# Graph attention projections: score vectors folded into the weights, and the table stored in groups

## The edit

gat_conv no longer calls project_rows. It forms W a_src and W a_dst on DVE (head by head) and puts them behind the weights, so that one product of 128 + 2 x heads columns (136 in the first call, 130 in the second) gives rows and scores. The rows are turned straight from their buffer without being staged, and the transposes of group i + 1 are issued ahead of the product of group i. DVE copies rows and scores out of PSUM with six copies a group, and SP stores both for each group, in 20 transfers instead of 2.

```diff
-def gat_conv(nc, sem, m, tag, prepare, weight, a_src, a_dst, heads):
-    def finish(dve, product, at):
-        dve.tensor_copy(m.own[:, at, :], product)
-
-    project_rows(nc, sem, m, tag + "w", prepare, weight[:, :], finish)
-    s_tab, s_a = sem(tag + "_table"), sem(tag + "_source_scores")
+def gat_conv(nc, sem, m, tag, rows, weight, a_src, a_dst, heads):
+
+
+    B, W2, groups = 5, D + 2 * heads, NT // 5
+    s_tr, s_trc, s_wide = sem(tag + "_turned"), sem(tag + "_turned_copied"), sem(tag + "_weights_widened")
+    s_mm, s_out, s_tab = sem(tag + "_product"), sem(tag + "_rows_made"), sem(tag + "_table")
+    turned = [m.ps_t, m.ps_k]
     own_score = m.own_score[:, :, 0:heads]
-    with nc.Block() as block:
-        @block.sync
-        def _(sp):
-            rows = m.table_g.rearrange("(t p) d -> p t d", p=P)
-            sp.dma_start(rows[:, :, 0:D], m.own[:, :, :]).then_inc(s_tab, 16)
-            sp.wait_ge(s_a, 1)
-            sp.dma_start(rows[:, :, D:D + 4], m.a_s[:, :, :]).then_inc(s_tab, 16)
-            sp.wait_ge(s_tab, 32)
-
-        @block.vector
-        def _(dve):
-            products = m.sums[:, 0:NT * D].rearrange("p (t d) -> p t d", t=NT)
-            for a, to in ((a_src, m.a_s), (a_dst, m.a_d)):
-                dve.tensor_tensor(products, m.own[:, :, :], a[:, :].unsqueeze(1).broadcast_to([P, NT, D]), ALU.mult)
+    with ExitStack() as ctx:
+        rows_t = ctx.enter_context(nc.sbuf_tensor(tag + "_t", [P, 2, B, P], F32))
+        wide = ctx.enter_context(nc.sbuf_tensor(tag + "_wide", [P, W2], F32))
+        products = ctx.enter_context(nc.sbuf_tensor(tag + "_products", [P, 2, D], F32))
+        with nc.Block() as block:
+            @block.sync
+            def _(sp):
+                table = m.table_g.rearrange("(t p) d -> p t d", p=P)
+                for i in range(groups):
+                    at = slice(i * B, (i + 1) * B)
+                    sp.wait_ge(s_out, i + 1)
+                    sp.dma_start(table[:, at, 0:D], m.own[:, at, :]).then_inc(s_tab, 16)
+                    sp.dma_start(table[:, at, D:D + 4], m.a_s[:, at, :]).then_inc(s_tab, 16)
+                sp.wait_ge(s_tab, 32 * groups)
+
+            @block.tensor
+            def _(pe):
+                def turn(i):
+                    for b in range(B):
+                        last = pe.transpose(turned[i % 2][:, b // 3, (b % 3) * P:(b % 3 + 1) * P], rows[:, i * B + b, :],
+                                            m.ident[:, :])
+                    last.then_inc(s_tr, 1)
+
+                turn(0)
+                for i in range(groups):
+                    k = i % 2
+                    if i + 1 < groups:
+                        turn(i + 1)
+                    pe.wait_ge(s_trc, i + 1)
+                    if i == 0:
+                        pe.wait_ge(s_wide, 1)
+                    after(pe, s_out, i - 1)
+                    for b in range(B):
+                        last = pe.matmul(m.ps_o[:, k, b // 3, (b % 3) * W2:(b % 3 + 1) * W2], rows_t[:, k, b, :], wide[:, :],
+                                         start=True, stop=True)
+                    last.then_inc(s_mm, 1)
+
+            @block.scalar
+            def _(act):
+                for i in range(groups):
+                    k = i % 2
+                    act.wait_ge(s_tr, i + 1)
+                    after(act, s_mm, i - 1)
+                    act.copy(rows_t[:, k, 0:3, :], turned[k][:, 0, 0:3 * P].rearrange("p (b n) -> p b n", b=3))
+                    act.copy(rows_t[:, k, 3:5, :], turned[k][:, 1, 0:2 * P].rearrange("p (b n) -> p b n", b=2)).then_inc(s_trc, 1)
+
+            @block.vector
+            def _(dve):
+                dve.tensor_copy(wide[:, 0:D], weight[:, :])
+                for n, a in enumerate((a_src, a_dst)):
+                    dve.tensor_tensor(products[:, n, :], weight[:, :], a[:, :], ALU.mult)
+                dve.tensor_scalar(m.loop_off[:, :], m.has_loop[:, :], BIG, -BIG, ALU.mult, ALU.add)
                 dve.drain()
-                dve.tensor_reduce(to[:, :, 0:heads], heads_of(products, heads), AX, ALU.add)
-                dve.drain().then_inc(s_a, 1)
-            top, rest = m.top[:, :, 0:heads], m.top[:, :, 4:4 + heads]
-            split_in_three(dve, [m.a_d_parts[:, :, k * heads:(k + 1) * heads] for k in range(3)], m.a_d[:, :, 0:heads], rest)
-            dve.tensor_tensor(top, m.a_s[:, :, 0:heads], m.a_d[:, :, 0:heads], ALU.add)
-            dve.tensor_scalar(m.loop_off[:, :], m.has_loop[:, :], BIG, -BIG, ALU.mult, ALU.add)
-            dve.drain()
-            dve.scalar_tensor_tensor(own_score, top, 0.2, top, ALU.mult, ALU.max)
-            dve.drain()
-            dve.tensor_tensor(own_score, own_score, m.has_loop[:, :].unsqueeze(2).broadcast_to([P, NT, heads]), ALU.mult)
-            dve.drain()
-            dve.tensor_tensor(own_score, own_score, m.loop_off[:, :].unsqueeze(2).broadcast_to([P, NT, heads]), ALU.add)
+                dve.tensor_reduce(wide[:, D:W2].rearrange("p (n h) -> p n h", n=2),
+                                  products[:, :, :].rearrange("p n (h c) -> p n h c", h=heads), AX, ALU.add)
+                dve.drain().then_inc(s_wide, 1)
+                for i in range(groups):
+                    dve.wait_ge(s_mm, i + 1)
+                    for bank, n in ((0, 3), (1, 2)):
+                        at = slice(i * B + 3 * bank, i * B + 3 * bank + n)
+                        made = m.ps_o[:, i % 2, bank, 0:n * W2].rearrange("p (b w) -> p b w", b=n)
+                        dve.tensor_copy(m.own[:, at, :], made[:, :, 0:D])
+                        dve.tensor_copy(m.a_s[:, at, 0:heads], made[:, :, D:D + heads])
+                        dve.tensor_copy(m.a_d[:, at, 0:heads], made[:, :, D + heads:W2])
+                    dve.drain().then_inc(s_out, 1)
+                top, rest = m.top[:, :, 0:heads], m.top[:, :, 4:4 + heads]
+                split_in_three(dve, [m.a_d_parts[:, :, k * heads:(k + 1) * heads] for k in range(3)], m.a_d[:, :, 0:heads], rest)
+                dve.tensor_tensor(top, m.a_s[:, :, 0:heads], m.a_d[:, :, 0:heads], ALU.add)
+                dve.drain()
+                dve.scalar_tensor_tensor(own_score, top, 0.2, top, ALU.mult, ALU.max)
+                dve.drain()
+                dve.tensor_tensor(own_score, own_score, m.has_loop[:, :].unsqueeze(2).broadcast_to([P, NT, heads]), ALU.mult)
+                dve.drain()
+                dve.tensor_tensor(own_score, own_score, m.loop_off[:, :].unsqueeze(2).broadcast_to([P, NT, heads]), ALU.add)
...
-                gat_conv(nc, sem, m, "g1", prepare_x, m.w_g1, m.a_src1, m.a_dst1, 4)
+                gat_conv(nc, sem, m, "g1", m.X, m.w_g1, m.a_src1, m.a_dst1, 4)
...
-                gat_conv(nc, sem, m, "g2", prepare_h, m.w_g2, m.a_src2, m.a_dst2, 1)
+                gat_conv(nc, sem, m, "g2", m.own, m.w_g2, m.a_src2, m.a_dst2, 1)
```

More of the change, by code:

```diff
@@ L2478, in gat_layer @@
 def gat_layer(nc, m):
[L2479 to L2483, removed]
     def rows_of_sums(dve, acc, heads, bias):
```

## What the kernel has to compute

```python
def _gat_conv(x, src, dst, W, a_src, a_dst, bias, heads, ch, concat):
    h = (x @ W).reshape(n, heads, ch)
    alpha_s = jnp.einsum('nhc,hc->nh', h, a_src)
    alpha_d = jnp.einsum('nhc,hc->nh', h, a_dst)
    e = jax.nn.leaky_relu(alpha_s[src] + alpha_d[dst], NEG_SLOPE)
    ...                                  # softmax of e over the edges of one dst
    out = jax.ops.segment_sum(h[src] * alpha[:, :, None], dst, num_segments=n)
    ...
h = _gat_conv(x, src, dst, W1, a_src1, a_dst1, b1, HEADS, HID, concat=True)     # 4 heads of 32
h = jax.nn.elu(h)
out = _gat_conv(h, src, dst, W2, a_src2, a_dst2, b2, 1, OUT_DIM, concat=False)  # 1 head of 128
```

## Where the time went without the edit

| | |
|---|---|
| median of 3 runs | 8971.96 us |
| the profiled execution's own time | 8983.9 us |
| its span in the trace | 8982.4 us |
| busy: PE, DVE, POOL, ACT | 74%, 56%, 48%, 35% |
| mean granted TensorE clock | 0.719 |
| gat_conv, first call: staging begins, last score written | 5179.13, 5243.77 us |
| gat_conv, second call: staging begins, last score written | 6423.69, 6489.31 us |

### Profiler output for the unedited kernel

One profiled execution on the slowest core, in us unless ns is written; L12 is line 12 of the kernel. 1 busy time (PEld: TensorE's weight loads), 2 busy tenths in 40 slices (PEclk: granted clock), 3 DMA queues, 4 the chain that ended last, 5 costly groups with the idle time before them and its releaser, 6 DMA issues. The chain is left out here.

```text
span 8982.4 us, 152361 instructions
## 1 busy us (share of the span) xinstructions
PE 6684.9 (74%) x40123; PEld 5145.7 (57%) x40123; DVE 5006.0 (56%) x17909; ACT 3105.0 (35%) x8333; POOL 4321.3 (48%) x4382
## 2 busy tenths in 40 slices
PE   6347777599552999999999957766367776677775
PEld 4247777577441666666666646555255554277775
DVE  3557777566645444444444456666655555644444
ACT  1035544488321000000000046666266664133332
POOL 0367777477765000000000147777177775077775
PEclk9556656799775999999999955555555555866555
DMA  3679888433100555555555522222322223222223
GB/s 105 91 190 282 279 279 278 107 87 86 39 1 28 187 188 191 187 187 186 191 188 188 179 50 55 54 53 54 37 54 54 54 54 46 118 52 52 52 52 51
DMA packets 611629, 1048.13 MB, mean 117 GB/s; under 512 B 197092, under 2 KB 440404, under 8 KB 575954
## 3 DMA queue, kind: packets, MB, share of 16 engines
q1 hardware_dynamic: 412834, 743.13, 26.0%
q0 software_dynamic: 151584, 282.98, 13.9%
q10 hardware_dynamic: 46480, 13.69, 1.0%
HBM read 851.64 MB, written 187.79 MB: 116 GB/s over the span
## 5 line engine op out<-in xcount | busy, mean ns | idle before, releaser
L1877 PE MATMUL ps_o<-hop_parts,hop_adj 128*128 128x384 bf16 x12985 | 2153.9, 326 | 159.4 <-ACT hop_parts L1903 159.4
L1877 PEld LDWEIGHTS ps_o<-hop_parts,hop_adj 128*128 128x128 bf16 x12985 | 1271.0, 98 | 1002.1 <-issue 157.1
L1910 POOL TENSOR_TENSOR a_d<-hop_norm,minus_half 128x1 f32<-128x1 f32 x49 | 44.4, 907 | 2264.6 <-DVE hop_norm L1959 2264.6
L2134 POOL DMA_INDIRECT g2p_got<-table_g,src_idx x832 | 820.0, 986 | 428.4 <-issue 221.5
L1521 POOL DMA_INDIRECT r_got<-table_r,rel_idx x832 | 809.2, 973 | 431.4 <-issue 213.3
L2134 POOL DMA_INDIRECT g1p_got<-table_g,src_idx x832 | 817.1, 982 | 320.6 <-issue 234.9
L797 POOL DMA_INDIRECT adj_dram<-t_val,t_idx x782 | 827.7, 1058 | 295.8 <-issue 252.7
L1125 POOL DMA_INDIRECT a_got<-table_vq,src_idx x832 | 804.0, 966 | 338.7 <-issue 237.4
L1009 ACT COPY g1w_t<-ps_t 128x512 f32<-128x512 f32 x5 | 2.9, 585 | 2280.5 <-PE ps_t L993 2280.5
L2285 DVE TENSOR_TENSOR gat_sums<-gat_sums,ps_o 128x132 f32 (+1 forms) x1560 | 454.2, 291 | 381.3 <-issue 374.7
L2177 PE MATMUL ps_o<-g2p_weighted,g2p_hot 128*128 128x129 f32 x1664 | 497.9, 454 | 150.4 <-DVEq L2313 130.1
(11 more groups left out here) (520 smaller groups left out, 14007.9 us busy)
## 6 DMA issues: line engine op xcount, KB each, us to landing
hop_adj<-adj_dram SPq DMA_DIRECT2D x265, 1568.0 KB, 6.8
adj_dram<-zeros SPq DMA_DIRECT2D x53, 1568.0 KB
acc<-key_dram SPq DMA_DIRECT2D x208, 256.0 KB, 4.4
rows_dram<-a_got SPq DMA_DIRECT2D x208, 256.0 KB, 4.4
v_rows<-rows_dram SPq DMA_DIRECT2D x208, 256.0 KB
table_r<-rel_o SPq DMA_DIRECT2D x50, 512.0 KB, 2.6
a_got<-table_vq,src_idx POOLq DMA_INDIRECT x832
g1p_got<-table_g,src_idx POOLq DMA_INDIRECT x832
```

The lines of the kernel that those rows point to most:

```text
L1877: last = pe.matmul(bank(at), adj[slot][:, s * P:(s + 1) * P], rows(hop, s), start=(s == 0), stop=(s == TILES - 1 and extra))
L2134: pool.indirect_dma_start(got[:, j % STEPS, u, :], None, table, bass.IndirectOffsetOnAxis(ap=m.src_idx[:, c:c + 1], axis=0)).then_inc(s_ga ...
```

## Expected

The prediction took the stores, not PE, to close each call's stretch near 36 us: 64.6 less 36 saves 28 us a call, 56 us in all, giving 8916 us, range 8904 to 8934 us.

## Measured

New time over old: 0.9911, so faster.

The changed kernel takes 8894.57 us (median of 6 runs, 8881.47 to 8904.16) against 8971.79 us before (6 runs, 8966.18 to 8984.04). The ratio is 0.9911, with a 95% interval of 0.9900 to 0.9923: 77 us faster, and between 69 and 90 by the interval. The profiled execution took 8896.1 us.

What follows compares the result with a forecast made beforehand.

Steps and rivals of the forecast that it cites:

- The place is one line of work (DVE, PE, stores), nothing overlaps.: Projection, score passes and stores before the gathers, twice in the kernel: DVE, PE and stores stand in line, 64.6 us.
- The four passes of 6.83 us go, and the small copies that replace them are hidden.: Score passes over 6400 elements on DVE go; copies behind PE, about 1.5 us a group, hidden; last 3.3 us stay.
- A group costs PE 2.2 to 2.3 us at the high clock and 3.9 at the low, with three groups low, 31 us with the filling.: Projection on PE: early transposes leave only PE's own work per group, some 28 us plus about 3 to fill.
- The stores begin 6 us late, queue up and close the stretch.: Stores before the gathers: 2.7 us a group against PE's 2.3 at the high clock, so stores, not PE, end it.
- The stores end near 36 us.: End of each call's stretch: stores start some 6 us late, transfer 26 to 27 us, and end near 36 us.
- Each of the two calls is 64.6 us long before the change.: Projection and score passes up to the gathers: 64.6 us in the first call, about the same in the second.
- The strongest way to the other side: Twenty small stores a call pay 3.5 us more apiece; call some 70 us longer, kernel near 9050 us; slower: 0.03.

## Review

### Why the direction was right and the gain too small

The cause of the gain: what stood in line before (projection, then the score passes on DVE with the stores under them, then the gathers) now runs side by side, and the passes are gone. From the last operation on the input rows to the start of the gather pass, the two calls went from 66.7 and 73.0 us to 32.4 and 36.6 us, 70.8 us together, against 77 us by the medians. Both halves are needed. With the stores put back behind all groups, 29.5 us of the 70.8 are lost (stretches of 47.3 and 51.1 us, 8925.4 us for the kernel), because the stores, once hidden under the passes, come to light. With the passes put back and the stores kept in groups, 42.4 us are lost (54.1 and 57.2 us, 8926.2 us). The early transposes are worth 11.0 us (37.6 and 42.3 us without them, one run). What the dropped staging of the rows is worth was not tried by itself.

The prediction was 8916 us, with 8904 to 8934 as its range, 56 us of gain. Point by point:

- *The place is one line of work (DVE, PE, stores), nothing overlaps.* Right for the projection, the passes and the gathers. The stores did overlap before the change: they landed by 5239.1, while DVE still worked until 5243.8. In the traces before and after, the gather pass that follows is the same within 1 us (1172.5 and 1173.2 us up to the next call), so what is won here arrives.
- *The four passes of 6.83 us go, and the small copies that replace them are hidden.* Right. The six copies of a group take 1.2 us (1.5 were put down), and PE needs 1.7. The small DVE work at the end takes 3.1 us (3.3 were put down).
- *A group costs PE 2.2 to 2.3 us at the high clock and 3.9 at the low, with three groups low, 31 us with the filling.* Too high. The trace before gave 1.38 us for a product and 0.71 for the transposes, and they were added up. In the trace after, the transposes begin before the product's row has ended and the next product before theirs has (1.32 and 0.71 us within 1.70). The granted clock also stayed at half for 5.5 us, where it was 9.9 before. PE was through after 20.2 us where 31 were expected, and DVE after 24.8 where 34 were. This cost the forecast nothing, because the stores ended later than either.
- *The stores begin 6 us late, queue up and close the stretch.* Right: the first is issued 6.1 us after the first transpose, and gat_pass starts 5.7 us after DVE's last operation. With rows and scores in one store a group that wait shrinks to 0.3 us, and the stretches are 6.2 and 5.9 us shorter.
- *The stores end near 36 us.* This is the step that failed: the mechanism was right, and the stores' length was put too high. Behind the 6 us stood 26 to 27 us of transfer, from 17.6 and 12.4 us to landing, and then some 3 us more that the prediction does not name. The stretch ended 30.6 us after the first transpose, and 29.5 in the second call: 24.5 and 24.1 us from the first store on, not 30. With both stores issued at once behind the groups they took 23.5 us in all, 16.1 for the rows and 7.4 more for the scores. The two issues before the change, below, show where most of the surplus lay: from the first issue (5212.84) to the last landing (5226.66 and 12.4 us) it is 26.2 us, and the landing is in it already, so nothing was to be added. The other 2 us or so are open. Both landing times were read while DVE streamed through 6400 elements a partition: the rows landed in 17.6 us there, and in 16.1 with no such pass beside them. The store of the scores began there while the rows were still under way and took 12.4 us; with the rows done and such a pass beside it, it took 9.2. Whether the passes slowed the rows was not tried by itself.
- *Each of the two calls is 64.6 us long before the change.* A little short. From the staging to the gather pass it was 64.9 us in the first call and 65.9 in the second.

```profile
5212.84 0.38 SPq L2453 DMA_DIRECT2D table_g<-g_rows  x1
5226.66 0.38 SPq L2455 DMA_DIRECT2D table_g<-a_s  x1
```

Why the stores close the stretch can be read per group: by the 16.1 and 23.5 us for ten groups, a group's rows need 1.6 us and its rows and scores 2.35, and DVE hands over a group every 1.70. With the 16-byte pieces the stores fall behind; without them they keep up.

In sum: 5.4 and 6.5 us too much for the stores' end in the two calls, 1.6 us too little for the stretches before, and 1.2 us of rounding (28.6 to 28, twice) make 14.7 us of the 14.8 by which the stretches beat the forecast. The other 6 us up to the medians are less than the width of the interval (69 to 90 us faster). The strongest way to the other side, twenty small stores each paying 3.5 us of their own, did not come: twenty in groups took about 24 us and two large ones 23.5, so start and landing overlap on the queue.

### What to carry to other kernels

Work off DVE uncovers what ran beneath it: before it is taken away, look at which transfer was hidden under it, and see that it starts earlier. Size a series of stores by the time from first issue to last landing, and add no landing to it; a sum of landing times counts what overlaps twice. Then set it, per group, against the time in which the engines make a group. If a few narrow columns go to the same table as wide rows, put them side by side in the buffer and store them as one piece: here the 16-byte pieces, 3% of the bytes, held the next stage back by 6 us a call.

### What the runs showed of the hardware

The engine that issues a store can be held by it. In the changed kernel the later stores of rows kept SP for 0.8 to 1.9 us each instead of 0.36 (1.57 us for the last of the first call), and with both stores at the end the issue of the second took 10.85 us, while the first was under way. With half the pieces no issue took longer than 0.38 us.

The granted clock did not rise after the same time in the same place of these kernels. Windows of the first projection before the change (columns: PE, PEld, DVE, ACT, POOL busy, granted clock, DMA share, GB/s):

```profile
5179.70:5189.60 9.90, 8.21 (x35) 7.27 (x35) 2.58 (x6) 1.51 (x4) 0.00 (x0) 0.50 0.00 0
5189.60:5211.50 21.90, 15.13 (x117) 13.02 (x115) 9.87 (x22) 6.03 (x16) 0.00 (x0) 0.99 0.00 1
```

after it:

```profile
5164.10:5169.60 5.50, 5.46 (x25) 5.31 (x26) 1.79 (x9) 1.51 (x4) 0.00 (x0) 0.50 0.00 0
5169.60:5184.40 14.80, 14.76 (x127) 14.55 (x125) 10.03 (x52) 6.03 (x16) 0.00 (x0) 0.98 0.96 148
```

and with the early transposes undone:

```profile
5173.80:5179.30 5.50, 4.66 (x20) 4.18 (x20) 1.83 (x9) 0.75 (x2) 0.00 (x0) 0.51 0.00 0
5179.30:5201.00 21.70, 14.96 (x115) 13.13 (x114) 8.82 (x46) 6.03 (x16) 0.00 (x0) 1.00 0.47 112
```

PE stood at half clock (1.2 GHz) for 9.9, 5.5 and 5.5 us before it went to full (2.4 GHz), and was busy for 83%, 99% and 85% of that time. In the second calls it was 15.0 us before the change (granted clock 0.50, PE busy for 80%) and 3.5 us after it (0.50, 98%). What decided between these times stays open.
